# Moving one transpose of the spectral layers to another place in VectorE's hand-written order

## The chip, the cores and the metric

One core of one Trainium2 chip runs the kernel. The metric is the device time of one execution in microseconds (us), where lower is better. The profiled execution is one of the three timed ones.

## What is computed

The input is 64 images of 64 x 64 pixels with 3 channels. A lifting matrix makes 32 channels of them, and then four layers follow, each of this form:

```python
x1 = irfft2( einsum('bixy,ioxy->boxy', rfft2(x)[:, :, :20, :20], sw) )   # spectral convolution
x2 = einsum('bchw,oc->bohw', x, cw) + cb[None, :, None, None]            # 1x1 convolution
x  = gelu(x1 + x2)
```

A head of two small matrices reduces the 32 channels to one value per pixel (32 -> 64, gelu, 64 -> 1). A retention block and a mixture of 64 experts over the 64 x 64 result follow. The change touches only the four layers.

## The kernel before

The images are handled in pairs (`PAIRS` = 32). The Fourier transforms are matrix products on TensorE. A product can contract only over the partitions, so VectorE turns 32 x 32 blocks between one product and the next. All of one layer l for pair t, with the lines of the profile:

- Inverse part: `turn_modes(l, t)` on VectorE (L766, one transpose) makes `turned_k`, which has two buffers. `inverse_h(l, t)` on TensorE (L541) reads it and writes PSUM banks 4 to 7. `turn_inverse(l, t)` on VectorE (L776, two transposes) reads those banks. `conv(l, t)` on TensorE (L563) writes banks 0 to 3, and `inverse_w(l, t, 0)` and `inverse_w(l, t, 1)` (L579) add to them. ScalarE applies the gelu (L890) and sends the result to DRAM, from where it comes back as `xin` of the next layer.
- Forward part of the next layer: `turn_act(l+1, t)` on VectorE (L741, two transposes), then `dft_w` on TensorE (L474) into banks 4 to 7, `turn_w` on VectorE (L752, two transposes, out of banks 4 to 7), `dft_h` on TensorE (L486) into banks 0 and 1, and `turn_h` on VectorE (L758, one transpose) into `modes`.

Between two layers `mix(l)` on TensorE (L527) multiplies the modes by the weights. Its results are copied out by VectorE (L800, L802, L807) and ScalarE.

The two parts are interleaved by hand and no planner orders them. Every engine works through its own list strictly from the front. The list of TensorE for step j of a layer that is not the last is:

```python
if j >= 3: take(w_turned, ...(forward(l + 1, j - 3), 1))   # waits for turn_w(j-3): banks 4-7
inverse_h(l, j + 1)                                        # itself waits for turn_modes(j+1)
if j >= 4: take(modes_set, forward(l + 1, j - 4) + 1)      # waits for turn_h(j-4): banks 0, 1
conv(l, j); inverse_w(l, j, 0)
take(act_turned, ...(j - 2)); take(inv_turned, ...(j + 1)) # waits for turn_act and turn_inverse
dft_w(forward(l + 1, j - 2)); inverse_w(l, j, 1)
dft_h(forward(l + 1, j - 3))
```

In VectorE's list, `turn_inverse(j+1)` waits for `inverse_h(j+1)`, `turn_w(j-2)` for `dft_w(j-2)`, and `turn_h(j-3)` for `dft_h(j-3)`. `turn_modes(t)` waits only for `inverse_h(t-2)`, because of the two buffers. In layers 1, 2 and 3 the steps of TensorE run in a hardware loop, two steps to a round (`steps`), with semaphores stepped back at the end of each round. Layer 0 is written out. Layer 3 is the last, so its steps have no forward part: there VectorE has only `turn_inverse` and `turn_modes`.

Of the kernel before, what the change touches and what calls it, by code (L numbers as in the profile page):

```python
# [21 lines left out]
PAIRS = IMAGES // 2  # L22
# [123 lines left out]
def flat(t):  # L146

    names = " ".join("abcd"[:len(t.shape) - 1])
    return t.rearrange(f"p {names} -> p ({names})") if len(t.shape) > 2 else t
# [62 lines left out]
def tower(nc, banks, front, ident, ident_in, k_ident, h_dram, wqkv, k_rope, k_decay, x, x_turned, fc0, fc0_t, sw, cwt, cb, fc1_w, fc1_b, fc2_w, fc2_b,  # L212
# [4 lines left out]
    with ExitStack() as ctx:  # L217
# [105 lines left out]
        def forward(f, t):  # L323
            return QUARTERS + (f - 1) * PAIRS + t
# [7 lines left out]
        def after_mix(l, u):  # L332
            return l * MIX_STEPS + u + 1

        def after_inverse(l, t):
            return l * PAIRS + t + 1
# [10 lines left out]
        def after_set(l, t):  # L347
            return l * PAIRS + t + 1
# [368 lines left out]
        def mix_part(u, side, images=slice(0, IMAGES)):  # L717

            k, half = u // 2 * 2 + side, u % 2
            dst = modes[:, images, k, half * 10:half * 10 + 10].rearrange("p i (m r) -> p i m r", r=2)  # L720
            src = mix_sums(slice(0, 128), side, half)[:, 0:640].rearrange(
                "p (m i r) -> p i m r", i=IMAGES, r=2)[:, images]
            return dst, src
# [6 lines left out]
        def _(dve):  # L730

            def turn_act(f, t):

                dve.wait_ge(act_ready, after_set(f - 1, t))
                if t >= 2:
                    dve.wait_ge(w_done, forward(f, t - 2) + 1)
                for wh in range(2):
                    src = act_c[:, t % RING].rearrange("p i q m -> p (i q m)").rearrange(
                        "p (n s w) -> p n s w", s=2, w=WW)[:, :, :, wh * 32:(wh + 1) * 32]
                    dst = turned_w[:, t % 2, wh].rearrange("p i (n c s) -> p (i n) s c", c=CH, s=2)  # L740
                    last = nc.vector.transpose(dst, src)  # L741
                last.then_inc(act_turned, 1)

            def turn_w(n):

                dve.wait_ge(w_done, n + 1)
                for ph in range(2):
                    if n >= 2 and ph == 0:
                        dve.wait_ge(h_done, n - 1)
                    src = flat(banks[:, 4 + 2 * ph:6 + 2 * ph, :]).rearrange("p (n c s) -> p c n s", c=CH, s=2)  # L750
                    dst = turned_h[:, n % 2, ph, :].rearrange("p (b c m) -> p c b m", c=CH, m=2)
                    nc.vector.transpose(dst, src).then_inc(w_turned, 1)  # L752

            def turn_h(n, dst, at=0):

                dve.wait_ge(h_done, n + 1)
                src = banks[:, at:at + 2, 0:320].rearrange("p i (k c) -> p i k c", c=CH)
                nc.vector.transpose(dst, src).then_inc(modes_set, 1)  # L758

            def turn_modes(l, t):  # L760

                if t >= 2:
                    dve.wait_ge(inv_h_done, after_inverse(l, t - 2))
                src = modes[:, 2 * t:2 * t + 2].rearrange("p i (b k) m -> p (i b) k m", k=2)
                dst = turned_k[:, t % 2, :].rearrange("p (n o k) -> p n k o", o=CH, k=2)
                nc.vector.transpose(dst, src).then_inc(modes_turned, 1)  # L766

            def turn_inverse(l, t):

                dve.wait_ge(inv_h_done, after_inverse(l, t))  # L770
                if t >= 2:
                    dve.wait_ge(summed, after_out(l, t - 2, 1))
                for i in range(2):
                    src = flat(banks[:, 4 + 2 * i:6 + 2 * i, :]).rearrange("p (n o k) -> p o n k", o=CH, k=2)
                    dst = inv_out[:, t % 2, i].rearrange("p a s b o r -> p o (a s b) r")
                    nc.vector.transpose(dst, src).then_inc(inv_turned, 1)  # L776
# [19 lines left out]
            for l in range(LAYERS):  # L796
                last = l == LAYERS - 1
                for u in range(MIX_STEPS - 1):
                    dve.wait_ge(mixed, after_mix(l, u))
                    nc.vector.tensor_copy(*mix_part(u, 1)).then_inc(mix_out["dve"], 1)  # L800
                dve.wait_ge(mixed, after_mix(l, MIX_STEPS - 1))
                nc.vector.tensor_copy(*mix_part(MIX_STEPS - 1, 1, slice(0, 4))).then_inc(few_set["dve"], 1)  # L802
                dve.wait_ge(mix_out["dve"], after_mix(l, MIX_STEPS - 2))
                dve.wait_ge(few_set["dve"], l + 1)
                dve.wait_ge(few_set["act"], l + 1)
                turn_modes(l, 0)
                nc.vector.tensor_copy(*mix_part(MIX_STEPS - 1, 1, slice(4, IMAGES))).then_inc(mix_out["dve"], 1)  # L807
                turn_inverse(l, 0)
                turn_modes(l, 1)
                dve.wait_ge(mix_out["dve"], after_mix(l, MIX_STEPS - 1))  # L810
                dve.wait_ge(mix_out["act"], after_mix(l, MIX_STEPS - 1))
                turn_modes(l, 2)
                for j in range(PAIRS):
                    if j + 1 < PAIRS:
                        turn_inverse(l, j + 1)
                    if not last and j >= 1:
                        turn_act(l + 1, j - 1)
                    if not last and j >= 2:
                        turn_w(forward(l + 1, j - 2))
                    if j + 3 < PAIRS:  # L820
                        turn_modes(l, j + 3)
                    if last:
                        continue
                    if 3 <= j < PAIRS - 1:
                        turn_h(forward(l + 1, j - 3), modes[:, 2 * (j - 3):2 * (j - 3) + 2])
                if not last:
                    turn_act(l + 1, PAIRS - 1)
                    turn_w(forward(l + 1, PAIRS - 2))
                    for t in range(PAIRS - 4, PAIRS):
                        if t == PAIRS - 2:  # L830
                            turn_w(forward(l + 1, PAIRS - 1))
                        turn_h(forward(l + 1, t), modes[:, 2 * t:2 * t + 2],
                               at=2 if t in (PAIRS - 3, PAIRS - 1) else 0)
# [1026 lines left out]
```

## Time and profile before

| what | value |
|---|---|
| median of three runs | 1548.72 us |
| lowest and highest run | 1544.01 and 1551.13 us |
| profiled execution: its time | 1544.01 us |
| profiled execution: span from first to last instruction | 1542.2 us |
| mean granted TensorE clock | 0.988 |
| busy share: TensorE matmul, VectorE, ScalarE, GpSimd | 89%, 77%, 35%, 6% |

The busy shares are means over the whole span, and stages with other limits lie in it: the steps of layers 0, 1 and 2 cover some 690 us, those of layer 3 some 170 us, the head and the blocks behind it the last 410 us. A share is read stage by stage. In a row of the timeline the first number is the start, the second the time from the start of the first to the end of the last instruction that the row merges, and the bracket at the end is the idle time of the engine before it, with what ended it. The stated length of an instruction reaches some hundredths of a microsecond past the start of the next one on VectorE, so the distance from start to start is the better price.

### The profile page before, as it was taken

What the parts mean: (1) busy time and instruction counts of PE and PEld (TensorE: products, weight loads), DVE (VectorE), ACT (ScalarE), POOL (GpSimd) and SP (SyncE); (2) the same over time, 40 slices, a digit from 0 to 9 for tenths busy, and PEclk for the clock granted to TensorE, in tenths of its full rate; (3) what the DMA queues carried; (4) which work ended last, traced back from release to release, by engine and by line L of the source; (5) the groups of instructions that cost most, each with busy time, mean ns of one, the idle gap of its engine ahead of it and who ended that gap; (6) DMA issues with size and microseconds to landing.
All of it is one profiled execution on the core that took longest, in us unless ns stands there. A gap on an engine that the chain in (4) does not pass through costs nothing. (4 is left out here: it accounts for less than half of the span.)

```text
span 1542.2 us, 69028 instructions
## 1 busy us (share of the span) xinstructions
PE 1369.6 (89%) x32216; PEld 704.4 (46%) x32216; DVE 1181.8 (77%) x1433; ACT 532.8 (35%) x673; POOL 92.4 (6%) x45
## 2 busy tenths in 40 slices
PE   8888999997999999879999998778779998989996
PEld 3544444445444444544444445445531117853332
DVE  4499999997999999789999997555510007878886
ACT  2422222223222222222222222333359994421221
POOL 1000000000000000000000000000000000036551
PEclk9999999999999999999999999999999999999998
DMA  6324242346666666566666663899997751056420
GB/s 230 115 115 164 116 163 119 133 166 224 249 247 244 249 241 255 177 255 246 245 245 245 245 250 130 311 372 387 375 377 278 280 190 59 8 129 152 116 76 14
DMA packets 59934, 315.80 MB, mean 205 GB/s; under 512 B 16704, under 2 KB 18688, under 8 KB 25984
## 3 DMA queue, kind: packets, MB, share of 16 engines
q1 hardware_dynamic: 36512, 177.95, 34.0%
q10 hardware_dynamic: 23264, 135.49, 21.4%
q8 instruction: 130, 2.13, 0.6%
q14 instruction: 28, 0.23, 0.1%
HBM read 176.05 MB, written 137.36 MB: 203 GB/s over the span
## 5 line engine op out<-in xcount | busy, mean ns | idle before, releaser
L890 ACT ACTIVATE act_c<-slots,conv_b 128x1024 f32<-128x1024 f32 x256 | 282.1, 1115 | 717.8 <-PE slots L579 717.8
L776 DVE STREAM_TRANSPOSE inv_out<-slots 128x1024 f32<-128x1024 f32 x256 | 304.7, 1229 | 96.7 <-PE slots L541 96.7
L579 PEld LDWEIGHTS slots<-inv_w,inv_out 64*64 64x64 f32 x16384 | 270.7, 136 | 198.9 <-issue 188.7
L579 PE MATMUL slots<-inv_w,inv_out 64*64 64x64 f32 x16384 | 301.6, 224 | 14.7 <-issue 9.6
L752 DVE STREAM_TRANSPOSE turned_h<-slots 128x1024 f32<-128x1024 f32 x200 | 238.0, 1229 | 24.5 <-PE slots L474 24.4
L474 PE MATMUL slots<-turned_w,fwd_w 32*64 32x512 f32 x3200 | 201.5, 599 | 28.7 <-DVE inv_out L776 22.1
L741 DVE STREAM_TRANSPOSE turned_w<-act_c 128x1024 f32<-128x1024 f32 x192 | 225.6, 1218 | 0.8 <-ACTq L893 0.8
L541 PE MATMUL slots<-turned_k,inv_h 64*64 64x320 f32 x2048 | 169.3, 444 | 53.7 <-DVE turned_h L752 30.4
L563 PE MATMUL slots<-xin,conv_w 32*32 32x512 f32 x3072 | 112.7, 605 | 29.3 <-DMA xin<-act_scratch 17.6
L486 PE MATMUL slots<-turned_h,fwd_h 64*64 64x320 f32 x1600 | 132.7, 443 | 1.3 <-DVE turned_h L752 1.3
L541 PEld LDWEIGHTS slots<-turned_k,inv_h 64*64 64x64 f32 x2048 | 71.0, 133 | 131.1 <-DVE turned_h L752 76.5
L474 PEld LDWEIGHTS slots<-turned_w,fwd_w 32*64 32x64 f32 x3200 | 69.3, 131 | 90.1 <-issue 87.2
L766 DVE STREAM_TRANSPOSE turned_k<-modes 128x640 f32<-128x640 f32 x128 | 102.9, 807 | 0.5
L1781 POOL TENSOR_TENSOR modes<-at_turned,modes 128x1024 f32<-128x1024 f32 x6 | 14.4, 2394 | 1375.2 <-DMA at_turned<-level_scratch 1367.1
L901 ACT ACTIVATE inv_out<-slots,b 128x512 f32<-128x512 f32 x86 | 89.7, 1111 | 2.1 <-PE slots L698 2.1
L758 DVE STREAM_TRANSPOSE modes<-slots 128x640 f32<-128x640 f32 x96 | 77.5, 809 | 2.3 <-PE slots L486 2.3
L850 DVE TENSOR_SCALAR modes<-slots,b 128x512 f32<-128x512 f32 x4 | 3.0, 751 | 95.9 <-PE slots L710 95.9
L698 PE MATMUL slots<-act_c,w 32*64 32x512 f32 x1024 | 71.4, 612 | 3.9 <-ACT inv_out L901 1.8
L486 PEld LDWEIGHTS slots<-turned_h,fwd_h 64*64 64x64 f32 x1600 | 52.1, 132 | 35.4 <-issue 5.4
L563 PEld LDWEIGHTS slots<-xin,conv_w 32*32 32x32 f32 x3072 | 24.3, 103 | 80.5 <-DVE modes L758 34.9
L527 PE MATMUL slots<-modes,mode_w 64*64 64x128 f32 x1600 | 49.8, 271 | 6.3 <-issue 5.2
L800 DVE COPY modes<-slots 128x640 f32<-128x640 f32 x36 | 29.7, 825 | 33.2 <-PE slots L527 33.2
(166 smaller groups left out, 1116.8 us busy)
## 6 DMA issues: line engine op xcount, KB each, us to landing
act_scratch<-act_c ACTq DMA_DIRECT2D x128, 1024.0 KB, 4.2
xin<-act_scratch SPq DMA_DIRECT2D x96, 1024.0 KB, 4.8
act_c<-act_scratch SPq DMA_DIRECT2D x32, 1024.0 KB, 6.1
mode_w<-in_sw_dram SPq DMA_DIRECT2D x20, 640.0 KB, 4.3
at_turned<-level_scratch SPq DMA_DIRECT2D x24, 256.0 KB, 4.2
at_ret_t<-level_scratch SPq DMA_DIRECT2D x20, 256.0 KB, 4.2
xin<-in_x_dram SPq DMA_DIRECT2D x4, 1024.0 KB, 8.6
turned_w<-in_x_turned_dram SPq DMA_DIRECT2D x3, 1024.0 KB, 5.4
```

Source lines behind the costliest of these rows:

```text
L474: mm = nc.tensor.matmul(banks[i * 64:(i + 1) * 64, 4 + p, :], fwd_w[p * 32:(p + 1) * 32, wh, :], turned_w[p * 32:(p + 1) * 32, n % 2, wh, ...
L486: mm = nc.tensor.matmul(banks[kwh * 64:(kwh + 1) * 64, at + i, 0:320], fwd_h[i * 64:(i + 1) * 64, parity, ph, :], turned_h[i * 64:(i + 1) ...
L541: mm = nc.tensor.matmul(banks[s * 64:(s + 1) * 64, 4 + 2 * i + kwh, 0:320], inv_h[rows, l % 2, s * 64:(s + 1) * 64], turned_k[rows, t % 2, ...
L563: nc.tensor.matmul(banks[q * 32:(q + 1) * 32, p, :], w, src, start=True, stop=False, skip_group_check=True)
L579: mm = nc.tensor.matmul(banks[half * 64:(half + 1) * 64, 2 * two + odd, at:at + 64], inv_out[rows, t % 2, i, two, s, 2 * half:2 * half + 2 ...
L741: last = nc.vector.transpose(dst, src)
L752: nc.vector.transpose(dst, src).then_inc(w_turned, 1)
L758: nc.vector.transpose(dst, src).then_inc(modes_set, 1)
L766: nc.vector.transpose(dst, src).then_inc(modes_turned, 1)
L776: nc.vector.transpose(dst, src).then_inc(inv_turned, 1)
L890: nc.scalar.activation(act_c[:, t % RING, :, at, :].rearrange("p i q m -> p q i m"), banks[:, at, :].rearrange("p q (i m) -> p q i m", i=2 ...
L901: nc.scalar.activation(unit[n % 3][:, part, :], banks[:, at, :], ACT.Gelu, bias=b1[:, 0:1]).then_inc(unit_set, 1)
```

## The change

In the loop over j of VectorE, `turn_modes` moves from behind `turn_w` to directly behind `turn_inverse`. It also runs one pair less ahead: iteration j now turns pair j+2 and not j+3, and the call for pair 2 ahead of the loop goes away, since iteration 0 does it. The number of instructions, their shapes, their waits and the lists of the other engines stay the same. The tests on `last` are only written in another way.

```diff
                 dve.wait_ge(mix_out["act"], after_mix(l, MIX_STEPS - 1))
-                turn_modes(l, 2)
                 for j in range(PAIRS):
                     if j + 1 < PAIRS:
                         turn_inverse(l, j + 1)
-                    if not last and j >= 1:
-                        turn_act(l + 1, j - 1)
-                    if not last and j >= 2:
-                        turn_w(forward(l + 1, j - 2))
-                    if j + 3 < PAIRS:
-                        turn_modes(l, j + 3)
+                    if j + 2 < PAIRS:
+                        turn_modes(l, j + 2)
                     if last:
                         continue
+                    if j >= 1:
+                        turn_act(l + 1, j - 1)
+                    if j >= 2:
+                        turn_w(forward(l + 1, j - 2))
                     if 3 <= j < PAIRS - 1:
                         turn_h(forward(l + 1, j - 3), modes[:, 2 * (j - 3):2 * (j - 3) + 2])
```

## Rows read from the trace of the kernel before

**Rows 1.** Busy time by stretch: the steady steps of layer 1, and layer 3.
```profile
core 0: us, PE busy (x) PEld busy (x) DVE busy (x) ACT busy (x) POOL busy (x), PEclk, DMA share, GB/s
387.00:617.00 230.00, 210.00 (x6076) 108.39 (x6048) 226.66 (x216) 60.25 (x54) 0.00 (x0) 1.00 0.65 247
955.00:1130.00 175.00, 137.63 (x5352) 86.11 (x5324) 98.45 (x96) 63.81 (x60) 0.00 (x0) 0.98 0.92 353
```
**Rows 2.** VectorE's groups between 386.5 and 616.7 us (layer 1): busy, mean, idle before.
```profile
L776 DVE STREAM_TRANSPOSE inv_out<-slots 128x1024 f32<-128x1024 f32 x55 | 65.5, 1230 | 4.0 <-PE slots L541 4.0
L752 DVE STREAM_TRANSPOSE turned_h<-slots 128x1024 f32<-128x1024 f32 x54 | 64.3, 1229 | 0.0
...
L766 DVE STREAM_TRANSPOSE turned_k<-modes 128x640 f32<-128x640 f32 x26 | 20.9, 803 | 0.0
```
**Rows 3.** Timeline of two steady steps (one round of the loop) in layer 1.
```profile
505.76 2.38 DVE L776 STREAM_TRANSPOSE inv_out<-slots 128x1024 f32<-128x1024 f32 x2
...
508.07 2.34 DVE L741 STREAM_TRANSPOSE turned_w<-act_c 128x1024 f32<-128x1024 f32 x2
...
508.29 1.98 PE L474 MATMUL slots<-turned_w,fwd_w 32*64 32x512 f32 x32 [0.17 <-DVE inv_out L776]
...
510.36 2.38 DVE L752 STREAM_TRANSPOSE turned_h<-slots 128x1024 f32<-128x1024 f32 x2
...
511.21 1.31 PE L486 MATMUL slots<-turned_h,fwd_h 64*64 64x320 f32 x16
...
512.67 0.80 DVE L766 STREAM_TRANSPOSE turned_k<-modes 128x640 f32<-128x640 f32 x1
...
513.04 1.31 PE L541 MATMUL slots<-turned_k,inv_h 64*64 64x320 f32 x16 [0.52 <-DVE turned_h L752]
...
514.41 2.38 DVE L776 STREAM_TRANSPOSE inv_out<-slots 128x1024 f32<-128x1024 f32 x2 [0.21 <-PE slots L541]
...
521.31 0.81 DVE L766 STREAM_TRANSPOSE turned_k<-modes 128x640 f32<-128x640 f32 x1
...
521.44 1.31 PE L541 MATMUL slots<-turned_k,inv_h 64*64 64x320 f32 x16 [0.28 <-DVE turned_h L752]
522.04 0.81 DVE L758 STREAM_TRANSPOSE modes<-slots 128x640 f32<-128x640 f32 x1
522.82 2.38 DVE L776 STREAM_TRANSPOSE inv_out<-slots 128x1024 f32<-128x1024 f32 x2
```
**Rows 4.** Timeline near the end of layer 0, an iteration with no turn_modes.
```profile
320.39 0.81 DVE L758 STREAM_TRANSPOSE modes<-slots 128x640 f32<-128x640 f32 x1
...
320.52 1.31 PE L541 MATMUL slots<-turned_k,inv_h 64*64 64x320 f32 x16 [0.28 <-DVE turned_h L752]
...
321.90 2.38 DVE L776 STREAM_TRANSPOSE inv_out<-slots 128x1024 f32<-128x1024 f32 x2 [0.70 <-PE slots L541]
```
**Rows 5.** Timeline of layer 0: its first steady turn_inverse, and one late step.
```profile
91.03 2.38 DVE L776 STREAM_TRANSPOSE inv_out<-slots 128x1024 f32<-128x1024 f32 x2 [0.70 <-PE slots L541]
...
133.08 2.38 DVE L776 STREAM_TRANSPOSE inv_out<-slots 128x1024 f32<-128x1024 f32 x2
...
142.87 2.38 DVE L776 STREAM_TRANSPOSE inv_out<-slots 128x1024 f32<-128x1024 f32 x2 [0.21 <-PE slots L541]
```
**Rows 6.** Timeline at the start of layer 1, behind turn_inverse of pair 1.
```profile
370.71 0.80 DVE L766 STREAM_TRANSPOSE turned_k<-modes 128x640 f32<-128x640 f32 x1
370.85 1.31 PE L541 MATMUL slots<-turned_k,inv_h 64*64 64x320 f32 x16 [1.55 <-DVE inv_out L776]
```
**Rows 7.** Timeline of layer 3: an odd and an even step.
```profile
986.17 0.81 DVE L766 STREAM_TRANSPOSE turned_k<-modes 128x640 f32<-128x640 f32 x1
...
988.15 1.31 PE L541 MATMUL slots<-turned_k,inv_h 64*64 64x320 f32 x16 [0.79 <-issue]
...
991.83 0.80 DVE L766 STREAM_TRANSPOSE turned_k<-modes 128x640 f32<-128x640 f32 x1
992.44 1.27 PE L541 MATMUL slots<-turned_k,inv_h 64*64 64x320 f32 x16
```
**Rows 8.** Timeline: matmuls behind idle time of TensorE, layers 0 and 3.
```profile
89.65 1.31 PE L541 MATMUL slots<-turned_k,inv_h 64*64 64x320 f32 x16 [1.41 <-DVE turned_h L752]
...
974.16 0.63 PE L579 MATMUL slots<-inv_w,inv_out 64*64 64x64 f32 x25 [3.37 <-issue]
...
975.49 2.41 PE L541 MATMUL slots<-turned_k,inv_h 64*64 64x320 f32 x16 [0.69 <-issue]
```

## The prediction

> **What bounds the kernel now.** I read the busy times by stretch first, because the shares of the whole span mix stages. In the steady steps of layer 1 VectorE is busy for 226.66 of 230 us, TensorE for 210.00, and the DMA engines for 0.65 of their time; in layer 3 VectorE is busy for 98.45 of 175 us and the DMA engines for 0.92 [rows 1]. So in the layers that the change touches most, VectorE has hardly any idle time, and what little it has is read next in its groups. Over 27 steps of layer 1 it idles 4.0 us in all, every bit of it ahead of `turn_inverse`, waiting for `inverse_h` (L541), and nothing ahead of `turn_w` (L752) or `turn_modes` (L766) [rows 2]. The 55 transposes of L776 in that row are 28 starts of `turn_inverse`, two to a pair, so 27 distances.
>
> The timeline of two steps shows how close the two engines run. From start to start VectorE spends 2.31 us on `turn_inverse` (505.76 to 508.07), 2.29 on `turn_act` (to 510.36), 2.31 on `turn_w` (to 512.67), 0.73 on `turn_modes` (521.31 to 522.04) and 0.78 on `turn_h` (to 522.82), which is 8.42 us. The two steps together take 522.82 - 505.76 = 17.06 us, 8.53 each [rows 3]. The difference is the 0.21 us ahead of the `turn_inverse` at 514.41, once per round of the loop [rows 3].
>
> The second thing to see is a chain that runs around both engines. `turn_w` ends at 521.31, `inverse_h` starts at 521.44 and takes 1.31 us, and `turn_inverse` starts at 522.82, so 1.51 us pass from the end of `turn_w` to the start of `turn_inverse` [rows 3]. TensorE can't begin `inverse_h` before, since it overwrites banks 4 to 7, out of which `turn_w` reads. In these 1.51 us VectorE does exactly `turn_modes` and `turn_h`: 0.73 + 0.78 = 1.51. They cost nothing where they stand beyond their own time, and the chain `turn_inverse`, `turn_act`, `turn_w`, `inverse_h` is as long as VectorE's own work. Both are the limit at once.
>
> **The change part by part.** *turn_modes leaves the place behind turn_w.* Nothing takes its place there: `turn_h` follows, 0.78 us, and then `turn_inverse` must wait until `inverse_h` is through. The trace of before has an iteration of just this kind, at the end of layer 0, where no pair is left for `turn_modes`: `turn_w` ends at 320.39, `turn_h` starts there, `inverse_h` starts at 320.52, and `turn_inverse` starts at 321.90 after 0.70 us of idle time [rows 4]. That is again 1.51 us after the end of `turn_w`. So removing `turn_modes` there saves nothing.
>
> *turn_modes arrives between turn_inverse and turn_act.* There it pushes `turn_act` and `turn_w` back by 0.73 us. Cover would be there if `turn_w` had to wait for `dft_w` anyway. It hasn't: `dft_w` starts at 508.29, 0.22 us after `turn_inverse` ends, takes 1.98 us and ends at 510.27, and `turn_w` starts at 510.36, the moment `turn_act` is through [rows 3], with no idle time ahead of L752 in 27 steps [rows 2]. With `turn_modes` in front, `dft_w` is simply 0.7 us early. What is late next is the end of `turn_w`, then `inverse_h`, then the next `turn_inverse`. The new distance is 2.31 + 0.73 + 2.29 + 2.31 + 1.51 = 9.15 us.
>
> *Steps of layer 0.* From 91.03 to 321.90 lie 27 distances, 230.87 us [rows 4, 5]. I find 24 of them at 8.41 us (the 8.42 above, less its rounding) and three late ones, of which one is 133.08 to 142.87, 9.79 us [rows 5]; the three together take 230.87 - 24 x 8.41 = 29.03 us. The 24 grow by 9.15 - 8.41 = 0.74 each, 17.8 us. The late ones were held by TensorE, which came late with its matmuls by more than 0.7 us; there the new place of `turn_modes` lies in their shadow, and I put them at nothing. Ends: 27 x 0.74 = 20.0 if they grow too.
>
> *Steps of layers 1 and 2.* The distance was 8.53, since the end of each round of TensorE's loop costs 0.21 us once in two steps. It comes from TensorE: `dft_h` ends at 512.52, `turn_w` at 512.67, and `inverse_h` starts only at 513.04, 0.37 us later and not 0.13 [rows 3]. That is 0.52 us after the end of `dft_h`. With the change, `turn_w` ends 0.73 us later against `dft_h`, 0.88 us behind it, so the 0.52 us are over by then and the 0.21 us vanish. The growth is 9.15 - 8.53 = 0.62 us, 27 times in each of two layers: 33.5 us. If the 0.21 us stayed, it would be 5.7 us more.
>
> *Starts of the four layers.* `inverse_h` of pair 2 starts at 370.85, 0.14 us behind the end of `turn_inverse` of pair 1 at 370.71, while `turn_modes` of a later pair runs beside it [rows 6]. In the new order `turn_modes` of pair 2 itself stands at this place and `inverse_h` must wait for it: 0.73 us in each of four layers, 2.9 us. The two steps behind it have parts of the forward chain only, and I bound them by nothing and by 0.73 per layer, taking 0.4 for layers 1 and 2 and nothing for layer 0: 0.8 us.
>
> *Layer 3.* VectorE has 3 us of work in a step of some 5.5. In an odd step `turn_inverse` ends at 986.17 and `inverse_h` starts at 988.15, far behind any end of `turn_modes`; in an even one it ends at 991.83 and `inverse_h` starts at 992.44, and 991.83 + 0.73 + 0.13 = 992.69 would be 0.25 us later [rows 7]. There are up to 15 such steps, so the ends are nothing and 3.8 us. With the DMA engines at 0.92 of their time [rows 1] the loads of `xin` set the pace and most of it will be swallowed; I take 1 us.
>
> The sum is 17.8 + 33.5 + 2.9 + 0.8 + 1 = 56.0 us. Against the profiled execution's own 1544.0 us that is 1600.0 us. This execution was the fastest of three and lies 4.7 us under their median; from the median it would be 1604.7. I take 1602.
>
> One rule of the Trainium skill speaks against this sum. The trace shows VectorE busy for 226.66 of 230 us in layer 1 [rows 1], and the change leaves every one of its instructions. The Trainium skill, page "Perfetto Trace Analysis", section "Identifying the Most-Contended Engine", has the engine with the highest occupancy as the bottleneck and takes occupancy of VectorE as a fair measure of how close one is to its limit. By that rule the steps would stay at the 8.42 us of their work and the sum would be nothing. It is the second rival below.
>
> **The rivals.** *Faster.* If it were `turn_modes`, and not `turn_w`, that releases `inverse_h`, taking it from behind `turn_w` would let TensorE start earlier. For it speaks that the two stand side by side and `inverse_h` waits for both kinds. Then steps would fall to VectorE's bare work of 8.41: the late steps of layer 0 give 29.03 - 3 x 8.41 = 3.8 us, and layers 1 and 2 give 54 x 0.12 = 6.5 us, in all 10 us, so 1534 to 1538. Against it: `inverse_h` at 521.44 starts 0.13 us behind `turn_w`, while the `turn_modes` of 521.31 has 0.68 us still to go [rows 3], and it starts after the same 0.13 us where there is no `turn_modes` [rows 4]. It would decide only if `inverse_h` started at the end of `turn_modes` and not 0.68 us before it.
>
> *No change.* VectorE's work is the limit and the 0.73 us find other cover. That needs `dft_w` to end 0.7 us or more behind `turn_act`, or `inverse_h` to start before `turn_w` is through. The first happens in late steps alone; the second is ruled out by the wait. 1544 to 1549.
>
> *Half the price.* TensorE comes late in many more steps than the three of layer 0, and each late step swallows its 0.7 us. With half of the steps so, the growth is 28 us: 1572 to 1577. The 0.0 us ahead of L752 in layer 1 [rows 2] is against it.
>
> *The clock.* TensorE gets longer pauses. Between `dft_h` and `inverse_h` lie 0.28 and 0.52 us now [rows 3], and 1.0 after the change (0.88 + 0.13). A pause of 1.41 us at 89.65 left the matmuls at 1.31 us a group, that is at the full clock; behind 3.37 and 0.69 us of idle time the same 16 matmuls took 2.41 us, which is the lower of the two levels, 1.2 GHz [rows 8]. If it fell there, TensorE's busy time of a step, 210.00 / 27 = 7.8 us [rows 1], would grow by 2.41 / 1.31 to 14.3 us, and with its pauses of 1.4 us to 15.7, so that 81 steps took some 590 us more: about 2140 us. Pauses of 1.0 us are inside what kept the full clock.
>
> **How the numbers follow.** The forecast has 0.86. Faster has 0.03, no change 0.04, half the price 0.05, the clock 0.02. The forecast's own bounds are these: layer 3 and the starts -2 to +4, the late steps of layer 0 +2, the loop's end +6, another place of the late steps -6, and 1600 against 1605 as the base. That makes 1591 to 1611. To hold 8 in 10 this needs no reach to the other cases, and I open it a little downward, where half the price lies: 1588 to 1611. Changes within 0.5%, some 8 us, are what a measurement of this kernel can't tell from none. Slower by more has 0.86 + 0.05 + 0.02 = 0.93, the same 0.04, faster 0.03.
>
> **What would show each step.** In the changed kernel's timeline of a steady step the order is L776, L766, L741, L752, L758, and the distance between starts of `turn_inverse` is 9.15 us in all three layers, with no odd and even ones in layers 1 and 2. The idle time ahead of L776 is 0.70 to 0.73 us in each step and ends with L541; its sum over the 27 steps of layer 1 is 19 to 20 us, against 4.0 now [rows 2]. VectorE's busy time stays. `inverse_h` starts 0.13 us behind the end of `turn_w`, with 1.0 us of idle time ahead, and the clock stays at 1.00. Layer 3 is as long as now to 4 us. The prediction is wrong if `turn_w` has idle time ahead of it in most steps (`dft_w` was the limit), if `inverse_h` starts before `turn_w` ends, or if layer 3 grows by more than 4 us, which would mean that the pace there was not the loads'.

## The result: 3.2% slower

| | before | changed |
|---|---|---|
| median of four runs | 1546.69 us | 1595.34 us |
| lowest and highest | 1544.01 and 1551.13 | 1593.62 and 1600.01 |
| profiled execution: its time | 1544.01 us | 1591.21 us |
| profiled execution: span | 1542.2 us | 1589.4 us |
| mean granted TensorE clock | 0.988 | 0.991 |

The profiled execution of the changed kernel was a fifth one, beside the four. The ratio is 1.0317, with a 95% interval of 1.028 to 1.0353. The spans of the two profiled executions differ by 47.2 us. One run of all that follow, 1563.92 us of the kernel before with a shorter chain, was in a slower state, and its ratio leaves it out.

The timeline of a steady step in layer 1 of the changed kernel, as it answers to [rows 3]:

```profile
513.26 2.38 DVE L776 STREAM_TRANSPOSE inv_out<-slots 128x1024 f32<-128x1024 f32 x2 [0.70 <-PE slots L541]
...
515.56 0.83 DVE L766 STREAM_TRANSPOSE turned_k<-modes 128x640 f32<-128x640 f32 x1
515.78 1.98 PE L474 MATMUL slots<-turned_w,fwd_w 32*64 32x512 f32 x32 [0.39 <-DVE inv_out L776]
516.32 2.31 DVE L741 STREAM_TRANSPOSE turned_w<-act_c 128x1024 f32<-128x1024 f32 x2
...
518.55 2.33 DVE L752 STREAM_TRANSPOSE turned_h<-slots 128x1024 f32<-128x1024 f32 x2
518.70 1.31 PE L486 MATMUL slots<-turned_h,fwd_h 64*64 64x320 f32 x16
...
520.82 0.80 DVE L758 STREAM_TRANSPOSE modes<-slots 128x640 f32<-128x640 f32 x1
520.94 1.31 PE L541 MATMUL slots<-turned_k,inv_h 64*64 64x320 f32 x16 [0.93 <-DVE turned_h L752]
...
522.31 2.38 DVE L776 STREAM_TRANSPOSE inv_out<-slots 128x1024 f32<-128x1024 f32 x2 [0.70 <-PE slots L541]
```

`turn_modes` (L766) stands directly behind `turn_inverse`. `dft_w` (L474) ends at 517.76, and `turn_w` starts 0.79 us later, at 518.55. `inverse_h` (L541) still starts only when `turn_w` is through, 0.12 us behind 520.82, and `turn_inverse` then waits 0.70 us. The distance between two starts of `turn_inverse` is 522.31 - 513.26 = 9.05 us, where it was 8.41 and 8.65 in turns [rows 3].

VectorE's groups in the steady steps of layer 1 (413.4 to 657 us), then its busy time by stretch, in layer 1 (405 to 649 us) and in layer 3:

```profile
L776 DVE STREAM_TRANSPOSE inv_out<-slots 128x1024 f32<-128x1024 f32 x54 | 64.3, 1230 | 18.9 <-PE slots L541 18.9
L752 DVE STREAM_TRANSPOSE turned_h<-slots 128x1024 f32<-128x1024 f32 x54 | 63.4, 1217 | 0.0
```
```profile
405.00:649.00 244.00, 208.26 (x6040) 107.11 (x6016) 225.40 (x216) 60.24 (x54) 0.00 (x0) 1.00 0.60 232
1004.00:1178.00 174.00, 137.98 (x5296) 87.00 (x5264) 96.09 (x93) 63.70 (x60) 0.00 (x0) 0.98 0.92 349
```

VectorE does the same 216 transposes as in [rows 1], in 225.40 us and not 226.66, but they now take 244 us of time. The missing 19 us are the idle time ahead of L776, 4.0 us before [rows 2]. Its length has become the same in every step, 27 waits of 0.70 us, and `turn_w` (L752) still has none ahead of it. The clock stays at 1.00 in the steps.

Where the 47.2 us come from, out of the starts of `turn_inverse` in both timelines:

| stretch | before | changed | difference | forecast |
|---|---|---|---|---|
| layer 0, 27 steady distances | 230.87 | 244.82 | 13.95 | 17.8 |
| layers 1 and 2, 27 each | 229.99 + 230.43 | 244.80 + 244.64 | 29.0 | 33.5 |
| first four distances of the four layers | 94.01 | 98.21 | 4.2 | 3.7 |
| layer 3, the other 27 | 149.56 | 149.81 | 0.25 | 1 |
| all else | 607.3 | 607.1 | -0.2 | 0 |

"All else" is what lies outside the steps: the beginning, the stretches between two layers, and the head and the blocks behind it. The edits below hardly touch it, yet it takes between 604.8 and 614.6 us in their profiled executions. So the time of one execution is read to some 10 us only, and the distances between two starts of `turn_inverse` are the finer measure.

### The profile page after: what moved, and what is told of

It is laid out like the page before. It is cut to its first block and busy times, and to the rows that moved or that the text cites. A ratio compares the mean times of both kernels' runs of the same rounds, so it can differ in the third digit from the quotient of the medians.

```text
span 1589.4 us, 69028 instructions
## 1 busy us (share of the span) xinstructions
PE 1372.1 (86%) x32216; PEld 702.5 (44%) x32216; DVE 1177.5 (74%) x1433; ACT 532.5 (34%) x673; POOL 92.4 (6%) x45
## 3 DMA queue, kind: packets, MB, share of 16 engines
q8 instruction: 130, 2.13, 0.5%
## 5 line engine op out<-in xcount | busy, mean ns | idle before, releaser
L776 DVE STREAM_TRANSPOSE inv_out<-slots 128x1024 f32<-128x1024 f32 x256 | 304.7, 1229 | 152.3 <-PE slots L541 152.3
L541 PE MATMUL slots<-turned_k,inv_h 64*64 64x320 f32 x2048 | 169.2, 444 | 102.6 <-DVE turned_h L752 75.1
L752 DVE STREAM_TRANSPOSE turned_h<-slots 128x1024 f32<-128x1024 f32 x200 | 235.2, 1218 | 26.2 <-PE slots L474 26.1
L474 PE MATMUL slots<-turned_w,fwd_w 32*64 32x512 f32 x3200 | 206.8, 609 | 37.4 <-DVE inv_out L776 33.3
L541 PEld LDWEIGHTS slots<-turned_k,inv_h 64*64 64x64 f32 x2048 | 69.1, 133 | 183.1 <-DVE turned_h L752 123.3
L474 PEld LDWEIGHTS slots<-turned_w,fwd_w 32*64 32x64 f32 x3200 | 70.2, 132 | 101.7 <-issue 98.6
L766 DVE STREAM_TRANSPOSE turned_k<-modes 128x640 f32<-128x640 f32 x128 | 104.5, 816 | 0.5
```

The costliest lines, as they stand in the source:

```text
L474: mm = nc.tensor.matmul(banks[i * 64:(i + 1) * 64, 4 + p, :], fwd_w[p * 32:(p + 1) * 32, wh, :], turned_w[p * 32:(p + 1) * 32, n % 2, wh, ...
L541: mm = nc.tensor.matmul(banks[s * 64:(s + 1) * 64, 4 + 2 * i + kwh, 0:320], inv_h[rows, l % 2, s * 64:(s + 1) * 64], turned_k[rows, t % 2, ...
```

## The experiments

All ratios are against runs of the kernel before on the same chip. "Step" is the distance between two starts of `turn_inverse` in the steady part.

### The two halves of the change, each alone

Place only, three pairs ahead:

```diff
                         turn_inverse(l, j + 1)
+                    if j + 3 < PAIRS:
+                        turn_modes(l, j + 3)
                     if not last and j >= 1:
                         turn_act(l + 1, j - 1)
                     if not last and j >= 2:
                         turn_w(forward(l + 1, j - 2))
-                    if j + 3 < PAIRS:
-                        turn_modes(l, j + 3)
```

> One half of the change alone: turn_modes stands directly behind turn_inverse, but still three pairs ahead (pair 2 is turned before the loop as in the kernel before). Theory (the chain turn_inverse, turn_act, turn_w, inverse_h is lengthened by whatever stands in front of turn_w): the steady step is 9.06 us as in the changed kernel, and only the starts of the layers are as in the kernel before, so 1588 to 1594 us. Rival (the step is longer because pairs are turned only two ahead, and inverse_h waits for turn_modes): the steady step is 8.41 to 8.53 us and the time that of the kernel before, 1544 to 1551 us.

It took 1586.48 us, ratio 1.0222 (1.0164 to 1.028). That is just under the 1588 us stated, but far from the rival's 1544 to 1551. The interval leaves open whether the loss is above 2%; that there is one it doesn't. Nearly all steps are 9.06 or 9.07 us in all three layers, and the first distances of a layer are 4.77 and 3.81 us as in the kernel before, where the changed kernel has 4.87 and 4.62 (5.54 in layer 2). So the place alone makes the loss in the steps, and the distance of pairs adds only the starts. The starts are 4.1 us between the two timelines; the rest of what parts 1.0222 from 1.0317 can't be told from scatter.

Two pairs ahead only, in the old place:

```diff
-                turn_modes(l, 2)
                 for j in range(PAIRS):
...
                         turn_w(forward(l + 1, j - 2))
-                    if j + 3 < PAIRS:
-                        turn_modes(l, j + 3)
+                    if j + 2 < PAIRS:
+                        turn_modes(l, j + 2)
```

> The other half alone: turn_modes stays behind turn_w but turns only two pairs ahead, and pair 2 is turned by iteration 0. Theory: inverse_h now must wait for the turn_modes right behind turn_w, so the chain is longer by those 0.73 us at another place, and the steady step is 9.1 to 9.3 us: 1595 to 1606 us. Rival (the place alone makes the loss, the distance is free): steps of 8.41 to 8.53 us and 1545 to 1552 us.

It took 1622.15 us, ratio 1.0464 (1.0402 to 1.0525). The step is as the theory has it, 9.21 to 9.22 us, but the total lies 16 us above what was stated. Two things had been left out. In the first steps of a layer `turn_modes` stands behind `turn_act`, so `inverse_h` waits for that one too (a distance of 6.87 us in place of 5.35). And late steps come back (11.54, 11.24 and 10.56 us in layer 0). In the first of these `turn_w` waits 2.28 us for `dft_w`, which came late behind a pause of TensorE of 1.92 us. In layer 0 of the changed kernel no pause in `inverse_w` is longer than 0.68 us. Why they are longer here was not tried. The timeline of a step in layer 1:

```profile
509.53 0.80 DVE L766 STREAM_TRANSPOSE turned_k<-modes 128x640 f32<-128x640 f32 x1
...
510.26 0.81 DVE L758 STREAM_TRANSPOSE modes<-slots 128x640 f32<-128x640 f32 x1
510.48 1.31 PE L541 MATMUL slots<-turned_k,inv_h 64*64 64x320 f32 x16 [1.09 <-DVE turned_k L766]
511.72 1.15 PE L563 MATMUL slots<-xin,conv_w 32*32 32x512 f32 x32
511.85 2.38 DVE L776 STREAM_TRANSPOSE inv_out<-slots 128x1024 f32<-128x1024 f32 x2 [0.78 <-PE slots L541]
```

Now `inverse_h` is released by L766, which ends at 510.26, and it starts 0.22 us later; behind `turn_w` it starts 0.13 us later [rows 3]. This is the price of having the pair's own `turn_modes` on the chain, and a look at the code alone might take this for the harmless half.

### Other places

Between `turn_act` and `turn_w`, three pairs ahead:

```diff
                         turn_act(l + 1, j - 1)
+                    if j + 3 < PAIRS:
+                        turn_modes(l, j + 3)
                     if not last and j >= 2:
                         turn_w(forward(l + 1, j - 2))
-                    if j + 3 < PAIRS:
-                        turn_modes(l, j + 3)
```

> turn_modes between turn_act and turn_w, three pairs ahead. Theory: turn_w is pushed back as before, the steady step is 9.06 to 9.15 us and the time 1588 to 1597 us. The distance from turn_act to the instruction behind it tells why the changed kernel's step is 0.09 us shorter than the sum of the old distances: if turn_w used to start late by 0.06 us on the end of dft_w, turn_act to turn_modes takes 2.23 us here; if turn_act itself is slower while dft_w runs, it takes 2.29 us.

Two runs, median 1585.94 us, again just under the range stated, ratio 1.0219 (1.0149 to 1.0289). The steps are 9.05 to 9.13 us. VectorE's timeline, from 510.08 to 519.20:

```profile
510.08 2.38 DVE L776 STREAM_TRANSPOSE inv_out<-slots 128x1024 f32<-128x1024 f32 x2 [0.70 <-PE slots L541]
512.38 2.40 DVE L741 STREAM_TRANSPOSE turned_w<-act_c 128x1024 f32<-128x1024 f32 x2
514.67 0.84 DVE L766 STREAM_TRANSPOSE turned_k<-modes 128x640 f32<-128x640 f32 x1
515.39 2.38 DVE L752 STREAM_TRANSPOSE turned_h<-slots 128x1024 f32<-128x1024 f32 x2
517.65 0.85 DVE L758 STREAM_TRANSPOSE modes<-slots 128x640 f32<-128x640 f32 x1
519.20 1.25 DVE L776 STREAM_TRANSPOSE inv_out<-slots 128x1024 f32<-128x1024 f32 x1 [0.70 <-PE slots L541]
```

`turn_act` takes 2.29 us here though nothing behind it waits for `dft_w`. So the 2.29 us of before was not a hidden wait for `dft_w`. In both kernels `dft_w` starts 0.22 us after `turn_act`. In the changed kernel `turn_act` starts 0.54 us after `dft_w` and takes 2.23 us. The two durations go with these two orders in the other timelines too; what makes the difference isn't shown.

At the very end of the step, behind `turn_h`:

```diff
-                    if j + 3 < PAIRS:
-                        turn_modes(l, j + 3)
...
                         turn_h(forward(l + 1, j - 3), modes[:, 2 * (j - 3):2 * (j - 3) + 2])
+                    if j + 3 < PAIRS:
+                        turn_modes(l, j + 3)
```

> The kernel before with turn_modes at the very end of VectorE's step, behind turn_h, three pairs ahead (layer 3 unchanged). Theory (between the end of turn_w and the start of turn_inverse VectorE has 1.51 us free, whatever fills it): turn_h and turn_modes only change places, the step stays at 8.41 and 8.65 us, and the time within 0.5% of the kernel before. Rival (the old order itself is what makes it fast, because turn_modes starts together with inverse_h): the step is longer by more than 0.1 us, 1555 us or more.

In layer 3 it stays where it was. It took 1544.26 us, ratio 0.9986 (0.9961 to 1.001). The normal steps are 8.41 us in layer 0, and 8.41 and 8.65 in layers 1 and 2. So `turn_h` and `turn_modes` fit into the 1.51 us behind `turn_w` in either order.

### More work for VectorE

Into each step of layers 0 to 2 goes one more transpose of the shape of `turn_modes`, whose result nothing reads. In the changed kernel it stands in the gap behind `turn_w`:

```diff
                         turn_w(forward(l + 1, j - 2))
+                    if j + 3 < PAIRS:
+                        turn_spare(j + 3)
```

> The changed kernel with one more transpose per step behind turn_w (pair j+3 of modes into a spare buffer, of the same shape as turn_modes, 0.73 us, results unused), in layers 0 to 2, 87 times. Theory (VectorE waits 0.70 us there for inverse_h, the chain is the limit): it is hidden, the step stays at 9.06 to 9.12 us and the time at 1594 to 1601 us. Rival (VectorE's work sets the step): 0.73 us more in each, step 9.8 us, 1650 to 1660 us.

1596.97 us, ratio 1.0284 (1.0236 to 1.0333), against 1.0317 for the changed kernel without it. The busy time of layer 1 with the additional work:

```profile
410.00:650.00 240.00, 207.03 (x5936) 105.61 (x5936) 240.00 (x240) 59.90 (x54) 0.00 (x0) 1.00 0.60 232
```

VectorE is busy for all of 240 us and the steps of this layer are still 9.05 to 9.08 us. In layer 0 all are but two late ones, 9.63 and 9.50. So 0.73 us of work per step cost nothing: the changed kernel's limit isn't VectorE's work.

In the kernel before, it stands behind `turn_modes`:

```diff
                     if j + 3 < PAIRS:
                         turn_modes(l, j + 3)
+                    if not last and j + 3 < PAIRS:
+                        turn_spare(j + 3)
```

> The kernel before with the same additional transpose of 0.73 us behind turn_modes, 87 times in layers 0 to 2. In the kernel before chain and work are equally long, so here the work becomes the limit: 8.41 + 0.73 = 9.14 us a step, 1596 to 1604 us, about as slow as the changed kernel with the same work. A theory by which VectorE has spare time behind turn_w would leave it at 1547 us.

1590.54 us, ratio 1.0304 (1.0275 to 1.0332), somewhat less than stated. The step is 9.04 us. The timeline of a step in layer 1, with lines shifted by the added function:

```profile
500.82 2.34 DVE L788 STREAM_TRANSPOSE inv_out<-slots 128x1024 f32<-128x1024 f32 x2
...
503.08 2.33 DVE L743 STREAM_TRANSPOSE turned_w<-act_c 128x1024 f32<-128x1024 f32 x2
...
505.38 2.38 DVE L754 STREAM_TRANSPOSE turned_h<-slots 128x1024 f32<-128x1024 f32 x2
...
507.68 0.80 DVE L768 STREAM_TRANSPOSE turned_k<-modes 128x640 f32<-128x640 f32 x1
...
508.41 0.80 DVE L778 STREAM_TRANSPOSE spare<-modes 128x640 f32<-128x640 f32 x1
509.13 0.81 DVE L760 STREAM_TRANSPOSE modes<-slots 128x640 f32<-128x640 f32 x1
509.86 2.34 DVE L788 STREAM_TRANSPOSE inv_out<-slots 128x1024 f32<-128x1024 f32 x2
```

No brackets: VectorE never waits, and its bare work is 9.04 us, of which 0.73 are the added ones, so 8.31 without them. `turn_inverse` takes 2.26 us where its input was ready before (here), and 2.31 where it starts at the moment of release [rows 3]. The 8.41 us of the kernel before thus held some 0.1 us that were not work, and the chain alone set them. The steps of the kernel before with a shorter chain, 8.31 to 8.36 us (below), agree.

### A shorter chain

`inverse_h` writes banks 4 and 5 in its first half and 6 and 7 in its second, and the two transposes of `turn_w` free them in the same order. Here the first half waits only for the first transpose:

```diff
-            def inverse_h(l, t):
+            def inverse_h(l, t, after=None):
                 take(modes_turned, after_inverse(l, t))
+                if after is not None:
+                    take(w_turned, after_w_turned(after, 0))
...
                 for i in range(2):
+                    if i == 1 and after is not None:
+                        take(w_turned, after_w_turned(after, 1))
...
-                    if j >= 3 and not last:
-                        take(w_turned, after_w_turned(forward(l + 1, j - 3), 1))
-                    else:
+                    after = forward(l + 1, j - 3) if j >= 3 and not last else None
+                    if after is None:
                         take(inv_turned, after_inv_turned(l, j, 1))
-                    inverse_h(l, j + 1)
+                    inverse_h(l, j + 1, after)
```

On the changed kernel:

> The changed kernel, but inverse_h starts its first half (banks 4 and 5) when the first transpose of turn_w is through, and only its second half (banks 6 and 7) waits for the second. VectorE's list is that of the changed kernel. Theory (the loss is the chain through banks 4 to 7): half of inverse_h, 0.65 us, leaves the chain, the step falls from 9.06 to 8.41 us, and 81 steps give back some 50 us: 1541 to 1550 us. Rival (the loss comes from VectorE's new order itself, such as costs of going from one transpose to another): 1590 to 1600 us as in the changed kernel.

1562.6 us, ratio 1.0112 (1.0084 to 1.014). VectorE's list is that of the changed kernel to the last instruction, and two thirds of the loss are gone. The theory stands, but the time is 12.6 us above the 1541 to 1550 stated. The normal step is 8.53 us in layer 0, and 8.53 and 8.65 in turns in layers 1 and 2, where 8.41 was stated. In layer 0 there are also late steps again (11.70 and 9.80 us the longest), some 7 us in all. And "all else" is at 614.6 us, the most of any. The second half behind the wait, in layer 1 (lines shifted by 3 or 4):

```profile
516.20 0.82 DVE L761 STREAM_TRANSPOSE modes<-slots 128x640 f32<-128x640 f32 x1
...
516.34 0.77 PE L545 MATMUL slots<-turned_k,inv_h 64*64 64x320 f32 x8 [0.27 <-DVE turned_h L755]
...
517.18 2.38 DVE L779 STREAM_TRANSPOSE inv_out<-slots 128x1024 f32<-128x1024 f32 x2 [0.16 <-PE slots L545]
```

Half of `inverse_h` takes 0.77 us, not half of 1.31, and from the end of `turn_w` to `turn_inverse` there are 0.98 us where there were 1.49. That is 0.51 us off the chain and not 0.65. The step agrees: 9.05 - 0.51 = 8.54. The 0.21 us at the end of the loop's round, hidden in the changed kernel, come out again in part (8.65).

On the kernel before:

> The kernel before with the same split wait. Theory: VectorE's work of 8.35 to 8.41 us is left as the only limit, the 0.21 us per round of the loop in layers 1 and 2 and most of the late steps are hidden; 54 steps by 0.12 us and 3 to 4 us of late steps make it 8 to 11 us faster, 1535 to 1540 us. Rival (no gain, since the chain and the work are equally long already and something else holds the rounds): 1544 to 1551 us.

It isn't faster but 0.4% slower: 1551.94 us, ratio 1.0038 (1.0015 to 1.0061), over a wide spread of 1539.89 to 1558.2 us in the runs that the ratio is taken from. The normal steps did become shorter, 8.31 to 8.36 us in layer 0 and 8.36 and 8.60 in turns in layers 1 and 2. But in the profiled execution, one of the longest with 1558.2 us, eleven distances between the third and the last of layers 0 to 2 lie above 9.2 us, among them 12.67 and 11.48, where the kernel before has four. TensorE's waits over the whole execution say where (us in all, number, longest):

```profile
PE slots L583 <- issue: 15.8, 12, 3.4
```
```profile
PE slots L579 <- issue: 9.6, 7, 3.4
```

The first is of this kernel, the second of the kernel before (`inverse_w`, whose line is shifted). In "issue" TensorE waits for nothing that the profile shows. One thing in the trace goes with these pauses, the queue that fetches TensorE's instructions (q8). Each of the 13 pauses of more than 0.4 us in `inverse_w` and `dft_w` of layers 0 to 2 ends 1.2 to 1.5 us after a packet of this queue has ended, and so does each of the 6 in the kernel before. So they look like waits for instructions, which no run here varied. Why there are 13 and not 6 stays open.

### The loop's round

```diff
-                rounds = count // 2
+                rounds = count // 4
-                used = [(act_high, 2), (inv_turned, 4), (modes_turned, 2), (act_in[0], 16), (act_in[1], 16)]
+                used = [(act_high, 4), (inv_turned, 8), (modes_turned, 4), (act_in[0], 32), (act_in[1], 32)]
-                    used += [(act_low, 2), (act_turned, 2), (w_turned, 4), (modes_set, 2)]
+                    used += [(act_low, 4), (act_turned, 4), (w_turned, 8), (modes_set, 4)]
-                    for j in range(first, first + 2):
+                    for j in range(first, first + 4):
-                looped = 2 * ((PAIRS - 1 - first) // 2) if l > 0 else 0
+                looped = 4 * ((PAIRS - 1 - first) // 4) if l > 0 else 0
```

> The kernel before with four steps of TensorE instead of two in each round of its loop. Theory: the 0.21 us ahead of turn_inverse belong to the end of a round, so they come once in four steps instead of once in two: 13 fewer in layers 1 and 2 together, 2.7 us, too little to tell from the times, and in the trace three distances of 8.41 us stand beside one of 8.65. Rival (the 0.21 us come from the two halves of some buffer, not from the loop): they still alternate.

Neither foresaw the time: 1623.43 us, ratio 1.0512 (1.0483 to 1.0542). The steps no longer alternate, so the 0.21 us did belong to the loop. But in their place comes a distance of some 13.5 us at the end of nearly every round. The 27 steady distances are 33 us longer in layer 1 and 36 in layer 2, over six rounds each, so 5.5 to 6.0 us per round. One of them in the timeline of layer 1, with the busy time of that stretch:

```profile
429.47 0.80 DVE L766 STREAM_TRANSPOSE turned_k<-modes 128x640 f32<-128x640 f32 x1
...
433.47 2.41 PE L541 MATMUL slots<-turned_k,inv_h 64*64 64x320 f32 x16 [4.15 <-issue]
```
```profile
433.50:435.80 2.30, 2.30 (x16) 0.83 (x16) 0.00 (x0) 0.00 (x0) 0.00 (x0) 0.50 0.06 18
```

The queue that fetches TensorE's instructions, over the whole execution and then between 405 and 617 us alone, inside the loop of layer 1, first here and then in the kernel before:

```profile
q8 instruction: 240, 3.93, 1.0%
q8 instruction: 46, 0.75, 1.4%
```
```profile
q8 instruction: 130, 2.13, 0.6%
q8 instruction: 1, 0.02, 0.0%
```

`turn_w` has ended at 429.47, yet `inverse_h` starts 4.0 us later, and at the lower level of the clock (granted 0.50, and 2.41 us as in [rows 8]). The columns of the queue are packets, megabytes and share: 110 packets more in all, 1.8 MB. In the loop of layer 1 the kernel before fetches a single packet and this one 46. So TensorE holds the body of two steps from round to round, and the body of four is fetched anew; `inverse_h` starts 1.45 us after the last of two packets that fall into this standstill has ended. The Trainium skill, page "Runtime: NRT & Kernel Launch", section "Instruction fetch mechanics", says that a taken branch to code outside of what the engine holds forces a fetch by DMA before it can go on; the trace agrees, with 3.6 to 4.8 us of standstill ahead of `inverse_h` at the ends of the rounds of layers 1 and 2.

## Why the prediction was right

**The chain.** That the new place lengthens the chain and the old one gives nothing back are both shown: place only has the loss, other work fills the gap for nothing, `turn_modes` behind `turn_h` costs nothing, and shortening the chain at `inverse_h` gives back two thirds with VectorE's list untouched. One reading was a little off: VectorE's own work was taken as long as the chain, 8.42 us, but it is 8.31 us when nothing waits, so before the change too the chain was the longer of the two.

**The size of a step, +0.74 and +0.62 us.** Measured were 9.07 - 8.41 = 0.66 in layer 0 and 9.06 - 8.53 = 0.53 in layers 1 and 2. The sum of 9.15 took its durations from the old order, where `turn_w` starts just as `dft_w` ends. In the step shown above `turn_act` takes 2.23 us and not 2.29, and `turn_w` 2.27 and not 2.31; the wait ends 1.49 us behind `turn_w` and not 1.51; `turn_modes` takes 0.76 and not 0.73. This is the mis-sized term: 78 steps by 0.085 us are 6.6 us of the 8.8 by which the forecast of 56.0 was too high. The late steps make another 1.8, layer 3 and all else 0.95, and the starts took 0.5 more than forecast.

**The end of the loop's round.** The 0.21 us vanished in the changed kernel as forecast: all distances in layers 1 and 2 lie between 9.05 and 9.08 us.

**The late steps of layer 0.** This step failed. They were to stay at 9.79, 9.48 and 9.78 us in the shadow of TensorE; instead, all 27 are between 9.05 and 9.10. The pauses in TensorE's issue are still at the same matmuls but shorter. One of them, inside `inverse_w`, in the timeline of the kernel before and in that of the changed kernel:

```profile
137.51 0.82 PE L579 MATMUL slots<-inv_w,inv_out 64*64 64x64 f32 x36
...
139.92 0.64 PE L579 MATMUL slots<-inv_w,inv_out 64*64 64x64 f32 x26 [1.59 <-issue]
```

```profile
143.41 0.82 PE L579 MATMUL slots<-inv_w,inv_out 64*64 64x64 f32 x36
...
144.78 0.64 PE L579 MATMUL slots<-inv_w,inv_out 64*64 64x64 f32 x26 [0.55 <-issue]
...
146.67 1.31 PE L541 MATMUL slots<-turned_k,inv_h 64*64 64x320 f32 x16
```

The kernel before pauses for 1.59 us behind the same 36 matmuls, at 138.3. A packet of the instruction queue ended 0.10 us after them there, and 0.69 us before their end in the changed kernel, and both pauses end 1.2 to 1.5 us after the packet. So at the slower pace the pause is shorter, and the 0.9 us that TensorE now waits ahead of `inverse_h` take in the rest. It is worth 29.0 - 27.2 = 1.8 us.

**The starts of the layers.** For the first two distances of a layer together 0.73 us was forecast, and it is 0.91 in three layers (4.62 for 3.81, and 4.87 for 4.77), since `inverse_h` starts 0.22 us behind `turn_modes`; in layer 2 the second is 5.54 and it is 1.83. With the place alone changed they are gone. That the sum of 4.2 us came near the 3.7 is in part luck: over its first four distances layer 0 became 0.9 us shorter, since two late ones did, and layers 1 to 3 became 1.5, 2.5 and 1.1 us longer.

**Layer 3.** Its fast steps went from 4.25 to 4.62 us, more than the 0.25 us forecast, and the longer ones took it back: 0.25 us over the last 27 distances. The DMA share is 0.92 as before [rows 1], and `conv` waits for the loads of `xin` for 14.8 us in both kernels, so the pace stayed theirs.

**The rule of the busiest engine.** VectorE's work fell by 1.26 us in layer 1, and the stretch grew by 14.8. By the rule of the Trainium skill, page "Perfetto Trace Analysis", section "Identifying the Most-Contended Engine", the engine of highest occupancy is the bottleneck, and VectorE, busy for 98% of the time before, would have kept the steps as they were. The trace disagrees: what was the limit was a chain through two engines.

## What to carry to other kernels

When the busiest engine is nearly always busy, look whether a chain through it and a second engine is as long as its work. Then an instruction off the chain is free only in the stretch where the engine would wait for the other one; in front of any instruction on the chain it costs nearly its whole length (here 0.66 us of 0.73 in layer 0), and moving it earlier was as bad here as adding as much work (1.0317 and 1.0304). Test such a claim by putting useless work into the gap: if it is free, the chain and not the work is the limit.

## What the runs showed of the hardware that was not expected

- A loop body of two steps costs 0.21 us per round on TensorE. One of four steps makes each round of layers 1 and 2 longer by 5.5 to 6.0 us, with 3.93 MB of instructions fetched in all and not 2.13.
- In layers 0 to 2 of the kernel before, outside of the loops, TensorE's pauses of 0.65 to 1.74 us in `inverse_w` and `dft_w` end 1.3 to 1.5 us after a packet of its instruction queue has ended.
- Half of a group of 16 recorded matmuls takes 0.77 us, where the whole takes 1.31 us.
- `turn_inverse` and `turn_w`, two 128x1024 transposes each, take 2.26 us from start to start when their input has long been ready, and 2.30 to 2.31 when they start on its release or close to it. The release of `inverse_h` by `turn_modes` takes 0.22 us, and by `turn_w` 0.13.
